# Last phase: the transposes of the normalised rows move behind both halves of the out projection, their eviction is split, and the closing eviction goes ahead of it

### Which function is being tuned?

```python
x = x + ln(attn(ln(x)))
x = x + ln(ffn(ln(x)))

def attn(x):                       # 16 heads of 64, D = 1024
    q, k, v = split(x @ qkv_w.T + qkv_b)
    logits[o] = (q . shift(k, o)) / 8 * (1 + q . scale_embed[o]) + pos_bias[o]
    p = softmax over the 44 offsets o
    out = sum over o of p[o] * shift(v, o) * if_gain
    return (out * sigmoid(x @ gate_w.T + gate_b)) @ out_w.T + out_b

def ffn(x):                        # halves of 512
    real = x_real @ W_real.T - x_imag @ W_imag.T + bias_real
    imag = x_real @ W_imag.T + x_imag @ W_real.T + bias_imag
    return concat(real, imag)
```

### Which lines change?

The order of the calls in a turn becomes: closing eviction of tile s-3, both halves of the out projection of tile s-1, transposes of tile s-2 (before: first half, transposes, second half of the attention weights' turn, closing eviction, second half). The eviction of the transposes becomes two copies of 512 columns; the first matmuls of the second block wait for the first, the fifth for the second. The first statistics of the out projection wait for its first half alone, the second for its second half.

```diff
-    def stats(src0, src1, base, *waits):
+    def stats(src0, src1, base, *waits, second=None):
...
-        b1 = op("vector", lambda e: e.bn_stats(st[1], src1))
+        b1 = op("vector", lambda e: e.bn_stats(st[1], src1), second)
...
-    def proj(src, w, wrow, half, *waits):
+    def proj(src, w, wrow, half, *waits, late=None):
...
-                start=False, stop=(ic == 7)), done=(ic == 7))
+                start=False, stop=(ic == 7)), late if ic == 4 else None, done=(ic == 7))
...
     def d_op(tt, half):
         opb[tt, half], opm[tt] = proj(GA[tt % 2], wo_, obr, half, gat[tt], wol)
+        oph[tt, half] = opm[tt]
...
-        a = stats(src[0], src[1], 0, opm[tt])
+        a = stats(src[0], src[1], 0, oph[tt, 0], second=oph[tt, 1])
...
     def d_tr(tt):
-        for c in range(8):
-            tp = op("tensor", lambda e, c=c: e.transpose(ph[:, 7 * 1024 + c * 128:7 * 1024 + (c + 1) * 128],
-                                                         X2[tt % 2][:, c * 128:(c + 1) * 128], idb[:]),
-                    x2t[tt], bank[7], done=(c == 7))
+        for q in range(2):
+            for c in range(4 * q, 4 * q + 4):
+                tp = op("tensor", lambda e, c=c: e.transpose(ph[:, 7 * 1024 + c * 128:7 * 1024 + (c + 1) * 128],
+                                                             X2[tt % 2][:, c * 128:(c + 1) * 128], idb[:]),
+                        x2t[tt], bank[7], done=(c == 7))
         x2f[tt] = tp
-        bank[7] = xtt[tt] = op("scalar", lambda e: e.copy(XT[tt % 2], ph[:, 7168:8192]), tp, ffm.get(tt - 2))
+        for q in range(2):
+            xtt[tt, q] = op("scalar", lambda e, q=q: e.copy(
+                XT[tt % 2][:, q * 512:(q + 1) * 512], ph[:, 7168 + q * 512:7168 + (q + 1) * 512]),
+                tp, brt[0], ffm.get(tt - 2))
+        bank[7] = xtt[tt, 1]
...
-            ffb[tt, half], ffm[tt] = proj(XT[tt % 2], wbig, fbr, half, xtt[tt], wbl)
+            ffb[tt, half], ffm[tt] = proj(XT[tt % 2], wbig, fbr, half, xtt[tt, 0], wbl, late=xtt[tt, 1])
...
         if s < NQ:
             d_gate(s)
+        if old is not None:
+            d_fo(old)
         if pj is not None:
             d_op(pj, 0)
+            d_op(pj, 1)
         if tr is not None:
             d_tr(tr)
         if s + 1 < NQ:
             p_turn(NU + s + 1, 1, 4, "scalar")
         if s + 2 < NQ:
             p_sort(NU + s + 2, 1, "gpsimd")
-        if old is not None:
-            d_fo(old)
-        if pj is not None:
-            d_op(pj, 1)
         if pj is not None:
             d_ln(pj)
```

More of the change, by code:

```diff
@@ L812, in x_again @@
                           bass.AP(t["xs"], (HALO + tt * 128) * D, [[D, 128], [1, D]]), xsfree[tt % 4])
-    opb, ffb = {}, {}
+    opb, ffb, oph = {}, {}, {}
     pjn[0], pjbanks[0] = 0, 4
```

### What did one profiled run look like?

The page is one execution under the profiler, slowest core; times in us unless marked ns, Lnnn a source line. Parts: engine busy times, 40 slices in busy tenths (PEclk is TensorE's granted clock), DMA queues, the critical chain, the costliest instruction groups (busy, mean ns, idle before and its releaser), DMA issues.

```text
span 719.5 us, 15152 instructions; the slowest of 8 cores (712.5 to 719.5 us)
## 1 busy us (share of the span) xinstructions
PE 612.2 (85%) x5440; PEld 313.8 (44%) x5440; DVE 403.7 (56%) x756; ACT 341.1 (47%) x480; POOL 271.2 (38%) x282
## 2 busy tenths in 40 slices
PE   1899968999999999999993677756978999999973
PEld 0444434444444555555541355444434444444431
DVE  4455554423224288689842468543436777677763
ACT  3566653433332665555541454442356464645533
POOL 3088888400000333433213625622236545545120
PEclk9999988999999999999997779775999999999996
DMA  8948998465585588887756888599414464653311
GB/s 211 243 137 212 292 253 294 131 219 178 148 170 148 171 224 218 200 230 193 195 145 149 117 208 212 148 257 256 110 52 128 148 187 144 191 176 103 118 59 58
DMA packets 73976, 126.48 MB, mean 176 GB/s; under 512 B 31116, under 2 KB 34316, under 8 KB 73392
## 3 DMA queue, kind: packets, MB, share of 16 engines
q1 hardware_dynamic: 51136, 71.06, 36.2%
q0 software_dynamic: 8608, 24.47, 16.7%
q10 hardware_dynamic: 14160, 30.00, 11.4%
HBM read 85.39 MB, written 50.59 MB: 189 GB/s over the span
## 4 chain that ended last, share of the span: by engine, by line
PE 52%; DVE 15%; DMA 9%; issue 8%; POOL 7%; ACT 6%; SPq 2%; DVEq 0%; ACTq 0%; POOLq 0%
PE ps L318 19%; PE ps L347 14%; PE ps L834 5%; PE ps L481 4%; DVE stt L262 4%; DVE stt L263 3%; DVE rq L852 3%; PE ps L613 3%; PE ps L499 2%; SPq L62 2%; DMA simg<-rs 2%; POOL rq L236 2%; DMA rk<-plimg 2%; POOL rq L238 2%; DMA rk<-pcimg 2%
## 5 line engine op out<-in xcount | busy, mean ns | idle before, releaser
L318 PE MATMUL ps<-ry,rw 128*128 128x512 f16 x832 | 196.4, 390 | 24.7 <-ACT rx L671 12.1
L318 PEld LDWEIGHTS ps<-ry,rw 128*128 128x128 f16 x832 | 79.7, 100 | 119.8 <-issue 36.4
L376 DVE CAST rs<-ps 128x896 f16<-128x896 f32 x32 | 34.7, 1091 | 80.7 <-PE ps L395 74.6
L376 POOL COPY rk<-rk 128x896 f16<-128x896 f16 x28 | 50.5, 1811 | 74.9 <-PE ps L613 73.7
L347 PE MATMUL ps<-rw,ry 128*128 128x512 f16 x320 | 75.5, 380 | 0.0
L613 PE MATMUL ps<-idb,rk 128*112 128x128 f16 x512 | 42.0, 235 | 37.0 <-DVE rk L376 23.9
L674 POOL TENSOR_SCALAR ry<-rx,cst 128x512 f16<-128x512 f32 x32 | 33.4, 1047 | 84.9 <-ACT rx L671 84.8
L834 PE MATMUL ps<-rw 128*128 128x512 f16 x256 | 61.9, 385 | 0.0
L834 PE MATMUL ps<-rq,rw 128*128 128x512 f16 x256 | 60.5, 379 | 0.0
L376 DVE COPY rk<-rk 128x896 f16<-128x896 f16 x36 | 38.3, 1107 | 38.6 <-DMA rk<-pcimg 15.8
L613 PEld LDWEIGHTS ps<-idb,rk 128*112 128x112 f16 x512 | 38.1, 142 | 46.9 <-issue 41.8
(11 more groups left out here) (110 smaller groups left out, 1008.3 us busy)
## 6 DMA issues: line engine op xcount, KB each, us to landing
rk<-vimg SPq DMA_DIRECT2D x64, 224.0 KB, 4.9
rx<-xs SPq DMA_DIRECT2D x18, 512.0 KB, 9.7
rq<-xs SPq DMA_DIRECT2D x16, 512.0 KB, 4.0
out<-rq SPq DMA_DIRECT2D x16, 512.0 KB, 2.7
plimg<-zt ACTq DMA_DIRECT2D x7, 1024.0 KB, 20.3
simg<-rs SPq DMA_DIRECT2D x32, 224.0 KB, 2.9
pcimg<-zt ACTq DMA_DIRECT2D x7, 1024.0 KB, 4.4
vimg<-rv ACTq DMA_DIRECT2D x28, 256.0 KB, 3.3
```

The lines of the kernel that those rows point to most:

```text
L318: mm = op("tensor", lambda e, ic=ic, wof=wof: e.matmul(ps[:, b * 512:(b + 1) * 512], w[:, wof:wof + 128], yt[:, yo + ic * 512:yo + (ic + 1 ...
L376: return op(eng, lambda e: e.tensor_copy(dst, src), *waits)
```

### How long did it take before?

| | before |
| --- | --- |
| median time | 721.93 us |
| profiled execution, its own time | 721.81 us |
| span of its slowest core | 719.5 us |
| TensorE matmul busy | 612.2 us, 85% |
| VectorE (DVE) busy | 403.7 us, 56% |
| ScalarE (ACT) busy | 341.1 us, 47% |
| GpSimd (POOL) busy | 271.2 us, 38% |
| chain that ended last, by engine | PE 52%, DVE 15%, DMA 9%, issue 8%, POOL 7%, ACT 6% |
| the same by line, the two largest | PE L318 19%, PE L347 14% |

### What happened to the run time?

Change in run time: -0.77%.

The kernel after took 720.74 us (median of 17 runs, beside 724.98 us for 17 runs of the kernel before; both medians hold runs that a lower clock on one die made longer). The ratio, which leaves those out, is 0.9923, 95% interval 0.9896 to 0.9951: 0.77% faster, or 5.6 us of 721.93, with an interval of 3.5 to 7.5 us. The profiled execution took 717.94 us, its slowest core (core 1) 716.4 us.

The account below looks back on a forecast made before the run. It took ScalarE, between closing eviction and root, to set the steady turn in place of TensorE's order. 0.17 us a turn over some 13 turns, 2.2 us in all, and nothing at the ends gave 719.7 us, range 716.5 to 723.0.

Parts of the forecast that it names:

- at both ends of the phase I count nothing: Start and end of the last phase: an earlier first norm and a later last copy should about cancel, counted as zero.
- 0.17 us a turn: Steady turns of the last phase: root L848 starts at about 593.95 rather than 594.12, 2.2 us over some 13 turns.
- its bound: Steady turn: the statistics can't start before VectorE's gating ends, so at most 0.59 us of a turn can go.
- The way to a slower kernel that was named, 0.9 us a turn: Last phase: TensorE doesn't get ahead, root near 595.0, 0.9 us later in 13 turns: 733 us; slower by over 2%: 0.03.

### Why was the prediction right in its range and wrong in its place?

The prediction was 719.7 us, 2.2 us faster, all of it from some 13 steady turns of the last phase. Measured were 5.6 us (ratio 0.9923, interval 0.9896 to 0.9951). The direction and the range held, by luck: the term that should have carried the sum gave nothing, and the term set to zero gave everything.

- **Main cause of the measured outcome: the second half of the out projection no longer stands behind the weights' turn in the opening turns.** There the gate's leftover chunks fill ScalarE's queue, the eviction that frees a PSUM bank comes late, and TensorE, which works in order, stood 2.99 us at the weights' turn with a half projection behind it that needed neither that bank nor the copy into it. With both halves put first in turns 1 and 2 alone, and nothing else of the change, the kernel took 0.995 of the time before (0.9931 to 0.997, 3.6 us less), and these turns were 2.84 us shorter on the median core. The whole change made turns 1 to 3 shorter by 4.3 us. With the change in turns 4 to 19 alone the ratio was 1.0009 (0.9985 to 1.0034).
- **The other 1.5 us of the opening are a side effect of the order.** Before, a 128x1 product on VectorE with both operands in SBUF (L884, on the path to the closing scalars of turn 3) started while GpSimd's sorting copy ran, and took 1.75 us instead of 0.22. The new order puts the weights' turn, and with it the copy, later. With that copy held back alone, the product took 0.22 us and the turn was 1.5 us shorter on the cores whose clock stayed up; in the time of the slowest core this could not be seen (0.9996, 0.9977 to 1.0016).
- **The step "at both ends of the phase I count nothing" failed.** The forecast had read one steady turn and the end of the phase, and took the opening for more of the same. The opening turns' own wait, 2.99 us before the weights' turn, is in the timeline of before and is not in the sum. The end of the phase took 1.7 us longer (medians of 36.9 and 38.6 us in the two profiles), but 37.2 us in another kernel with the same code there; that the order lengthens it isn't shown.
- **The step "0.17 us a turn" failed, though its rows and its bound held.** The root of the norm was forecast 3.35 us after the start of the gating and came at 3.38, against 3.52 before. As forecast, TensorE's order no longer sets the turn: between the gatings of tiles 4 and 14 neither VectorE nor ScalarE waits for TensorE on any core, where VectorE waited 5.8 us before. Where nothing else came in, the loop through VectorE and ScalarE took 11.47 us, 0.10 less than the 11.57 before. But these ten turns went from 11.58 to 11.61 us in the mean, because the sum had left GpSimd out. The new order has GpSimd's sorting copy and the add behind it later in the turn, and the add meets a 128x1 product of VectorE (L855): it took up to 0.51 us instead of 0.15 and delayed what follows by 0.8 us over the ten turns; 0.8 us more went in three turns at other instructions, for a reason that isn't known. With the transposes' eviction in one piece the root came earlier (3.27 us), the product met the add in every turn, lost 3.7 us over the ten, and the turn was 11.80 us. That this is the reason is read from the traces, not shown by a run of its own. TensorE also has new waits for that eviction, 15.0 us in 15 waits over the phase against 1.2 us in one wait before, since the out projection's second half no longer covers it; they can reach the turn by way of GpSimd's copy and add, and how much they make there was not measured.
- **The way to a slower kernel that was named, 0.9 us a turn, did not come.** It needed TensorE to stay behind the gating; in a steady turn of the kernel after, the second half ends at 585.99 us and the gating at 586.81.
- **Part of the 5.6 us stays unplaced.** The phase is 2.8 us shorter in the mean of the eight cores of the two profiles. In the four other kernels measured, the change of the phase and that of the time agree within 0.6 us (3.2 and 3.6 us shorter with the order alone), so 5.6 us is probably high. The mean span of the eight cores points the same way, taken over the runs that the ratios count: 715.3 us before (measured with those four), 711.4 with the order alone, 711.7 with the whole change (measured at another time), so some 3.6 us for the whole change and no less for the order alone. The time is that of the slowest of eight, and with the old order of turn 2 a core can lose another 1.1 to 1.7 us when its clock is low behind the 3 us of idle: 10 of 24 cores did in three kernels with the old order, none of 24 in three with the new one. Cores also enter the phase up to 10 us apart (490.1 to 499.4 us before, 489.2 to 498.4 after), which the change doesn't touch. How much of the rest each of these makes was not measured.

### What carries over to other kernels?

In a software pipeline on in-order queues, put work that is ready in front of work that waits for another engine's queue, and look for such places in the turns that differ from the rest, the filling ones above all: one steady turn doesn't stand for them. When a reordering takes a wait away, ask what the moved work had been covering, and what it now runs beside. Look for instructions that grow, not only for waits: a product of 0.15 us that takes up to 0.5 beside another engine's add shows no idle time, and delays of this kind ate most of what the shorter loop of the steady turns had gained.

### What did the runs show of the hardware that was not expected?

GpSimd's copies and adds held up VectorE's products that read two operands from SBUF, and not those with one operand in PSUM. The 128x1 product L884 took 1.75 us where it met a GpSimd copy, ending with it to 0.02 us, and 0.22 us with the copy held back; a 128x1 product at L855 took 0.73 us instead of 0.15 and ended with GpSimd's add. Products with one operand in PSUM ran through GpSimd's add in their usual 1.41 us for two (583.28 to 584.69 in the kernel before, beside an add from 581.53 to 583.88). The Trainium skill, page "SBUF — State Buffer", section "SBUF: two separate sides", states this as a lock on a port pair that is held for the full instruction, for a VectorE instruction with two SBUF inputs against a GpSimd one that reads SBUF; the traces agree, with these numbers.

TensorE's clock made one projection half 1.7 us longer on some cores and not on others of the same run: after 2.98 us of idle the granted clock was 0.52 of full, the lower of the two levels (1.2 GHz), while eight matmuls ran in 3.54 us; on another core it was 1.00 (2.4 GHz) after the same idle, and they took 1.89 us. The Trainium skill, page "TensorE: Matmul & The Clock Gate", section "Part 1: The HAM clock gate (the "warmup" mystery)", gives the idle state as 1.2 GHz, and this agrees. Which cores fall could be told from the stretch before: in the three kernels with the old order, the ten cores that fell had been granted 0.99 to 1.00 between gates 0 and 1, and the fourteen that kept the full level 0.88 to 0.97 there, which had cost them 0.3 to 1.1 us already. A wait in front of dense matmuls can so cost more than its length, and the cost differs from core to core.
